# Norm moments one batch further ahead in three stages, and the mix stage's normalization on ScalarE

### What does this kernel compute?

```python
# channel mix (first layer)
h = _layernorm(x, axis=-1) * (1 + cb) + sb
x_prev = shift of h by one token
xr = mu_r * h + (1.0 - mu_r) * x_prev;  xk = mu_k * h + (1.0 - mu_k) * x_prev
r = sigmoid(xr @ W_r.T);  k = xk @ W_k.T
x = x + gb * (r * (square(relu(k)) @ W_v.T))
# rotary stage (second layer)
h = _layernorm(x, axis=-1) * (1 + ca) + sa
q, k, v = split(h @ w_qkv);  q = apply_rotary(q);  k = apply_rotary(k)
# middle stage, after the causal attention
x = x + ga * (attention @ w_out)
h = _layernorm(x, axis=-1) * (1 + cb) + sb
q = h @ Wq + bq;  k = h @ Wk + bk;  v = h @ Wv + bv
```

### Which lines change?

In the mix stage VectorE takes only the moments, of batch b+3 in the step of batch b. GpSimd computes rstd and also shift = -mean * rstd, and ScalarE writes z as x * rstd + shift, of batch b+2, between its Square and its Sigmoid of batch b. In the rotary stage VectorE takes moments(b+3) after the third tile and runs normalize(b+2) after the first; GpSimd's power moves to the end of a batch. In the middle stage the whole chain ahead of the norm moves too: the transposes of the attention output, its projection, the residual and the moments are those of batch b+3, normalize(b+2) stands before them, and GpSimd's two operations for src are set apart, between the low parts. The stages' openings take one more batch before the loop, and their loops are one round or one batch shorter, with the rest written out.

```diff
-            def norm(b):
-                tile = lambda j: k.x[:, b * J + j, :]
-                ln.moments(nc, dve, tile, b)
-                dve.wait_ge(zT_done, b)
-                ln.apply(nc, dve, z, tile, b).then_inc(z_done, 1)
+            def moments(b):
+
+                dve.wait_ge(z_done, b)
+                ln.moments(nc, dve, lambda j: k.x[:, b * J + j, :], b)
...
-            norm(0)
+            for b in range(3):
+                moments(b)
             mix(0)
-            norm(1)
             mix(1)
-            norm(2)
+            moments(3)
             output(0)
-            with dve.Fori(1, B - 2) as b:
+            with dve.Fori(1, B - 3) as b:
                 mix(b + 1)
-                norm(b + 2)
+                moments(b + 3)
                 output(b)
+            mix(B - 2)
+            output(B - 3)
             mix(B - 1)
             output(B - 2)
             output(B - 1)
...
+            def scale_and_shift(b):
+                ln.rsqrt(nc, k, pool, b)
+                nc.gpsimd.tensor_tensor(minus_mean[:], ln.mv[:, :, 0], minus_one[:], ALU.mult).then_inc(mean_done, 1)
+                pool.wait_ge(mean_done, b + 1)
+                pool.wait_ge(ln.rstd_ready, b + 1)
+                nc.gpsimd.tensor_tensor(shift[:], minus_mean[:], ln.rstd[:], ALU.mult).then_inc(shift_done, 1)
+
+            nc.gpsimd.memset(minus_one[:], -1.0).then_inc(one_set, 1)
+            pool.wait_ge(one_set, 1)
             for b in range(3):
-                ln.rsqrt(nc, k, pool, b)
+                scale_and_shift(b)
             gate_r(0)
             with pool.Fori(1, B - 2) as b:
-                ln.rsqrt(nc, k, pool, b + 2)
+                scale_and_shift(b + 2)
                 gate_r(b)
             gate_r(B - 2)
             gate_r(B - 1)
...
-            def activate(b):
+            def normalize(b):
+                act.wait_ge(shift_done, b + 1)
+                act.wait_ge(zT_done, b)
+                for j in range(J):
+                    last = nc.scalar.activation(z[:, j, :], k.x[:, b * J + j, :], ACT.Identity,
+                                                scale=ln.rstd[:, j:j + 1], bias=shift[:, j:j + 1])
+                last.then_inc(z_done, 1)
+
+            def keys(b):
                 act.wait_ge(k_done, b + 1)
                 act.wait_ge(v_done, b)
                 nc.scalar.activation(kT[:], psK[:], ACT.Relu).then_inc(relu_done, 1)
+
+            def square(b):
                 act.wait_ge(relu_done, b + 1)
                 nc.scalar.activation(kT[:], kT[:], ACT.Square).then_inc(sq_done, 1)
+
+            def gate_of(b):
                 act.wait_ge(r_done, b + 1)
                 act.wait_ge(o_done, b)
                 nc.scalar.activation(r[:], psR[:], ACT.Sigmoid).then_inc(sig_done, 1)
 
+            def step(b, ahead=2):
+                keys(b)
+                if ahead > 0:
+                    modulate(b + 1)
+                square(b)
+                if ahead > 1:
+                    normalize(b + 2)
+                gate_of(b)
+
             act.wait_ge(zero_done, 1)
+            normalize(0)
             modulate(0)
-            modulate(1)
-            activate(0)
-            with act.Fori(1, B - 1) as b:
-                modulate(b + 1)
-                activate(b)
-            activate(B - 1)
+            normalize(1)
...
-            def round_(i, last=False):
+            def round_(i, rest=2 * rounds):
                 for p in range(2):
                     b = 2 * i + p
+                    left = rest - p
                     for j in range(J):
-                        if not (last and p == 1):
+                        if left > 1:
                             rotate(b + 1, [j])
                         split(b, p, [j])
-                        if j == 0 and not last:
-                            moments(b + 2)
-                        if j == 1 and not last:
+                        if j == 0 and left > 2:
                             normalize(b + 2)
+                        if j == 2 and left > 3:
+                            moments(b + 3)
 
             for b in range(2):
                 moments(b)
                 normalize(b)
+            moments(2)
             rotate(0, range(J))
             round_(0)
-            with dve.Fori(1, rounds - 1) as i:
+            with dve.Fori(1, rounds - 2) as i:
                 round_(i)
-            round_(rounds - 1, last=True)
+            round_(rounds - 2, rest=4)
+            round_(rounds - 1, rest=2)
...
-            def round_(i, last=False):
+            def round_(i, rest=2 * rounds):
                 for p in range(2):
                     b = 2 * i + p
+                    left = rest - p
                     for j in range(J):
-                        if not (last and p == 1):
+                        if left > 1:
                             add_rotated(b + 1, 1 - p, [j])
-                        if j == 1 and not last:
-                            ln.rsqrt(nc, k, pool, b + 2)
                         low_parts(b, p, [j])
-
-            for b in range(2):
+                        if j == J - 1 and left > 3:
+                            ln.rsqrt(nc, k, pool, b + 3)
+
+            for b in range(3):
                 ln.rsqrt(nc, k, pool, b)
             add_rotated(0, 0, range(J))
...
-            def load(b, p):
+            def load(b):
                 if not (isinstance(b, int) and b == 0):
                     sp.wait_ge(yg_done, b)
                 sp.dma_start(gate[:], k.mrows_dram[2, b].partition_broadcast(P)).then_inc(gate_loaded, 16)
                 sp.dma_start(att[:], k.att_dram[b]).then_inc(att_loaded, 16)
+
+            def load_modulation(b, p):
...
-            load(0, 0)
-            load(1, 1)
-            load(2, 0)
+            load(0)
+            load_modulation(0, 0)
+            load_modulation(1, 1)
+            load(1)
+            load(2)
+            load_modulation(2, 0)
+            load(3)
             with sp.Fori(0, rounds - 2) as i:
                 for p in range(2):
-                    load(2 * i + p + 3, 1 - p)
+                    load(2 * i + p + 4)
+                    load_modulation(2 * i + p + 3, 1 - p)
                     store(2 * i + p, p)
...
+                    pe.wait_ge(hT_done, b - 1)
...
-                pe.wait_ge(aT_done, min(b + 1, 2) if isinstance(b, int) else b + 1)
+                pe.wait_ge(aT_done, max(min(b + 2, B), 2) if isinstance(b, int) else b + 2)
...
-            def round_(i, last=False):
+            def round_(i, rest=B):
                 for p in range(2):
                     b = 2 * i + p
+                    left = rest - p
                     project_v(b, p)
-                    if not (last and p == 1):
+                    if left > 1:
                         transpose_h(b + 1)
                     project_qk(b, p, [0])
-                    if not last:
-                        transpose_attention(b + 2)
+                    if left > 3:
+                        transpose_attention(b + 3)
                     project_qk(b, p, [1])
-                    if not last:
-                        project_out(b + 2)
+                    if left > 3:
+                        project_out(b + 3)
                     project_qk(b, p, [2, 3])
...
+            transpose_attention(2)
+            project_out(2)
...
-            def round_(i, last=False):
+            def round_(i, rest=B):
                 for p in range(2):
                     b = 2 * i + p
+                    left = rest - p
                     add_bias(b, i, p)
-                    split(b, p, [0, 1])
-                    if not last:
-                        residual(b + 2)
-                    split(b, p, [2])
-                    if not last:
+                    split(b, p, [0])
+                    if left > 2:
                         normalize(b + 2)
-                    split(b, p, [3])
+                    split(b, p, [1])
+                    if left > 3:
+                        residual(b + 3)
+                    split(b, p, [2, 3])
...
-            def round_(i, last=False):
+            def round_(i, rest=B):
+                    left = rest - p
+                    low_parts(b, p, [0])
+                    if left > 2:
+                        scale_source(b + 2, i + 1, p)
+                    low_parts(b, p, [1])
+                    if left > 2:
+                        shift_source(b + 2, p)
+                    low_parts(b, p, [2])
+                    if left > 3:
+                        ln.rsqrt(nc, k, pool, b + 3)
+                    low_parts(b, p, [3])
+
+            for b in range(2):
+                ln.rsqrt(nc, k, pool, b)
+                scale_source(b, 0, b)
+                shift_source(b, b)
+            ln.rsqrt(nc, k, pool, 2)
```

(65 more changed lines are left out.)

### What did one profiled run look like?

The page is one execution under the profiler, slowest core; times in us unless marked ns, Lnnn a source line. Parts: engine busy times, 40 slices in busy tenths (PEclk is TensorE's granted clock), DMA queues, the critical chain, the costliest instruction groups (busy, mean ns, idle before and its releaser), DMA issues. The chain is left out here.

```text
span 3941.0 us, 63763 instructions
## 1 busy us (share of the span) xinstructions
PE 3430.1 (87%) x18656; PEld 1933.8 (49%) x18657; DVE 2485.5 (63%) x5517; ACT 1548.6 (39%) x2093; POOL 1090.2 (28%) x1108
## 2 busy tenths in 40 slices
PE   4999997878876999999789879999999754799998
PEld 3666665555543555555455513333333243566665
DVE  2565554875655766676355578888888377344444
ACT  0333331333442555555433426666666521111111
POOL 1355542225561000000055510000000044344444
PEclk7999998998886999999999969999999876899999
DMA  2000000002336333333155662222222185322221
GB/s 89 15 20 20 14 14 12 10 17 89 109 128 113 108 93 91 95 93 94 50 159 188 202 108 87 87 86 85 84 84 74 62 303 196 108 64 64 64 68 45
DMA packets 252831, 344.01 MB, mean 87 GB/s; under 512 B 36258, under 2 KB 214546, under 8 KB 252562
## 3 DMA queue, kind: packets, MB, share of 16 engines
q1 hardware_dynamic: 239826, 302.06, 25.5%
q0 software_dynamic: 9024, 36.86, 2.4%
q10 hardware_dynamic: 3840, 3.15, 0.7%
HBM read 211.66 MB, written 129.74 MB: 87 GB/s over the span
## 5 line engine op out<-in xcount | busy, mean ns | idle before, releaser
L1244 DVE TENSOR_REDUCE full_mx<-full_psS 128x1 f32<-128x512 f32 x1024 | 649.4, 687 | 59.5 <-PE full_psS L1102 57.7
L1200 ACT ACTIVATE full_pT<-full_psT 128x1024 f32<-128x1024 f32 x512 | 496.2, 1022 | 215.8 <-PE full_psT L1124 212.8
L1244 DVE TENSOR_REDUCE causal_mx<-causal_psS 128x1 f32<-128x128 f32 (+3 forms) x1024 | 454.3, 486 | 167.3 <-PE causal_psS L1106 158.2
L1200 ACT ACTIVATE causal_pT<-causal_psT 128x1024 f32<-128x1024 f32 (+3 forms) x512 | 340.9, 705 | 305.2 <-PE causal_psT L1128 302.9
L1102 PE MATMUL full_psS<-full_ks,full_qs 96*128 96x512 bf16 x1024 | 360.7, 397 | 19.7 <-DMA full_ks<-parts_dram 19.5
L1102 PE MATMUL causal_psS<-causal_ks,causal_qs 96*128 96x128 bf16 (+3 forms) x1024 | 289.0, 317 | 29.0 <-DMA causal_ks<-parts_dram 20.5
L1124 PE MATMUL full_psT<-full_qs,full_ks 98*128 98x512 bf16 x1024 | 303.2, 381 | 7.4 <-issue 4.2
L1124 PE MATMUL causal_psT<-causal_qs,causal_ks 98*128 98x512 bf16 (+3 forms) x1024 | 260.4, 308 | 31.9 <-issue 26.7
L1141 PE MATMUL full_psO<-full_pT,full_vp 128*32 128x512 f32 x2048 | 272.7, 605 | 0.2
L1102 PEld LDWEIGHTS full_psS<-full_ks,full_qs 96*128 96x128 bf16 x1024 | 94.3, 97 | 336.0 <-DVE full_mx L1244 235.3
L2112 PE MATMUL exp_psY<-moe_w,exp_hidT 128*128 x1088 | 248.9, 382 | 2.2 <-ACT exp_hidT L2149 1.2
(11 more groups left out here) (259 smaller groups left out, 5891.9 us busy)
## 6 DMA issues: line engine op xcount, KB each, us to landing
exp_rt<-rows_dram SPq DMA_DIRECT2D x68, 386.0 KB, 3.0
parts_dram<-rot_parts SPq DMA_DIRECT2D x16, 1536.0 KB, 6.0
causal_qs<-parts_dram SPq DMA_DIRECT2D x384, 64.0 KB, 2.2
parts_dram<-mid_parts SPq DMA_DIRECT2D x16, 1536.0 KB, 5.9
full_qs<-parts_dram SPq DMA_DIRECT2D x384, 64.0 KB, 2.2
causal_ks<-parts_dram SPq DMA_DIRECT2D x360, 64.0 KB, 2.2
full_ks<-parts_dram SPq DMA_DIRECT2D x360, 64.0 KB, 2.2
x_res<-in_x SPq DMA_DIRECT2D x16, 512.0 KB, 4.1
```

What stands on the lines that cost most here:

```text
L1200: nc.scalar.activation(pT[:, u % 2, 2 * pr:2 * pr + 2, first_q(kt):T], psT[:, pr, :, first_q(kt):T], ACT.Exp, scale=HD ** -0.5).then_inc(e ...
L1244: nc.vector.reduce_max(mx[:, qt, h:h + 1], psS[:, bank(b - 1, False, ("S", n)), 0:seen(qt)], axis=AX.X).then_inc(max_done, 1)
```

### How fast was the old version?

| | |
|---|---|
| Time, median of 3 runs | 3944.62 us (3943.21 to 3944.77) |
| Profiled execution | 3942.76 us, its span 3941.0 us |
| TensorE (PE) busy over the span | 3430.1 us, 87% |
| VectorE (DVE) busy | 2485.5 us, 63% |
| ScalarE (ACT) busy | 1548.6 us, 39% |
| GpSimd (POOL) busy | 1090.2 us, 28% |
| First and last start of the norm's apply, mix / rotary / middle | 652.5 to 854.4 / 880.4 to 1151.5 / 1972.3 to 2241.8 us |

### What did the forecast say?

TensorE was taken as the bound, idle mainly in waits for z. Gains of 88 + 28 us less 18 and 7 gave 91 us, a few more lost to new small waits: 3858 us, range 3838 to 3884.

### What happened to the run time?

About level: a run takes 0.5% more time than it did.

The changed kernel takes 3962.47 us (median of 6 runs, 3958.14 to 3968.43); the kernel before, beside it, 3943.39 us (3939.86 to 3944.77). The ratio is 1.005, 95% interval 1.0037 to 1.0063: slower by half a per cent, where 3858 us was forecast.

The account below looks back on a forecast made before the run.

Parts of the forecast that it names:

- The reading of what bounds the stages: All three stages: TensorE fullest, 87%, 82% and 89% busy; its main idle time one wait per batch for z, 88 us.
- The mix stage: Mix loop: TensorE's 21.4 us wait for z goes, VectorE sheds the apply; period from about 13.5 to near 12 us.
- The rotary stage: Rotary loop: TensorE's 45.0 us wait for z goes, a clock gain comes, some is given back; period near 15, not 18.
- the loss set against it: Rotary stage: VectorE tight, TensorE's first projection waits for the previous batch's last rotate; about 1.2 us per batch, 18 us.
- The second gain, from the clock: Rotary stage: granted clock 0.89 against 1.00 and 0.99 elsewhere; faster transposes and 512-column matmuls give 12 plus 16 us.
- the step that failed: Middle stage: TensorE's 21.7 us wait for z goes, so the period falls from 18.0 to about 16.4 us per batch.
- The way to no gain that was named: Rotary and middle stages: VectorE's order returns each wait at the batch boundary, openings on top; about 3950 us; slower 0.02.
- the 7 us that were set down for all three: Openings of the three stages: made longer by the change, costing perhaps 7 us.
- the sum of 91 us: Whole kernel: 88 us of waits for z plus 28 from the clock, less 18 in rotary and 7 for openings.

### Why was the prediction wrong, and what of it held?

**Main cause.** In the middle stage the change moved GpSimd's scaling of src(b+2) from behind the four low parts of batch b to a place ahead of three of them. (src is a modulated copy of z that the sync queue stores in DRAM; a low part is GpSimd's share of the three-way split of a block of q or k.) That scaling overwrites a buffer whose store is issued late, behind loads that wait for VectorE's gate product, the first half of the residual, and lands some 6 us after. Before, no low part of the batch stood behind it; now the second low part does, then VectorE's fourth rest (its share of the split of the fourth block, which reuses the buffer that the second low part reads), then TensorE's next batch, and with it the next gate product, which releases the next store. The period of the stage became that loop, 25.6 us instead of 18.0, and the stage 107.6 us longer. With the store issued ahead of those loads, in the step of the batch before, and nothing else changed, the kernel took 3851.7 us instead of 3962.5; with GpSimd's two operations put back behind the low parts alone it took 3857.4; with the middle stage wholly as before 3851.5. With the store issued 1.8 us sooner in the loop, the net gain of the link was 1.0 us and the period fell by the same 1.0 us, 3946.7 us in all.

**The reading of what bounds the stages was right.** TensorE was the fullest engine and its repeated idle time was the wait for z, 88 us in three stages. After the change that wait is gone in the middle stage and survives only in the openings of the others.

**The mix stage: right, gain undersized.** Expected was a period near 12 us instead of 13.5; two successive Relus start at 749.70 and 760.91, 11.2 us apart. TensorE's summed busy time per batch, 11.7 us, was taken as the floor. But that sum counts the end of the last matmul before each wait, which runs beside the next start once the wait is gone: in the changed kernel the value projection ends at 757.45 by the profile and the next matmul starts at 757.28. It came to about 11.0 us a batch (174.22 us in 178, at 11.2 us a batch), so 11.7 was no floor. ScalarE wrote z at 593 ns a tile and had the room. Measured gain 29.4 us.

**The rotary stage: right, the loss set against it too large.** 18 us were taken back for a VectorE that would hold up the first projection of each batch; TensorE waited 11.0 us in all for the rotate, and the period fell from 18.1 to 13.9 us (first to last apply, 853.0 to 1060.9, over 15) where 15 was estimated. The second gain, from the clock, came as argued, but smaller than its 28 us: the granted clock rose from 0.89 to 1.00, the transposes went from 385 to 292 ns, the 512-column matmuls from 659 to 605 ns. The 28 us were mean times multiplied by counts, and neighbouring matmuls overlap; over the whole stage TensorE's busy time in these two groups fell by 9.5 and 13.1 us, 22.6 in all. Measured gain 61.6 us.

**The middle stage: the step that failed.** "The middle stage should go from 18.0 to about 16.4 us per batch" took the wait for z off TensorE's time and set no new wait against it. That the change also moves GpSimd's two operations for src ahead was known, but what they wait for was not followed: the condition on the store of src two batches back, and where the sync queue issues that store. The period became 25.6 us instead of 16.4. The kernel before already showed the risk: the scaling waited for the store 11 times, 5.9 us in all, at the very end of GpSimd's step. Here a wait that small, on an operation behind which nobody stood, meant no slack at all, and not a cheap wait.

**The size of the loss.** TensorE's wait for VectorE's rest came to 89.4 us, 67.7 more than the 21.7 us for z. The clock added to it: in a batch the granted clock was 1.00 in the transposes, then TensorE stood for 6.8 us, and it was 0.50 in the next 4 us, the lower of the two levels, 1.2 GHz:

```profile
core 0: us, PE busy (x) PEld busy (x) DVE busy (x) ACT busy (x) POOL busy (x), PEclk, DMA share, GB/s
...
2051.40:2052.50 1.10, 1.05 (x9) 0.80 (x7) 0.00 (x0) 0.00 (x0) 0.00 (x0) 1.00 1.05 418
2052.50:2059.30 6.80, 0.00 (x1) 0.00 (x1) 0.81 (x2) 0.02 (x1) 4.36 (x3) 0.68 0.20 81
2059.30:2063.30 4.00, 4.00 (x7) 1.83 (x8) 1.08 (x1) 2.20 (x4) 3.92 (x5) 0.50 0.00 0
```

So the 512-column matmuls with Wq took 824 ns on average, against this group of the kernel before:

```profile
L1438 PE MATMUL mid_psQ<-mid_hT,mid_wq 128*128 128x512 f32 x128 | 59.9, 593 | 0.0
```

That is 27.5 us more busy time (87.4 less 59.9). These two make 95 of the 107.6 us; the transposes of the attention output, which come next at the low clock, add 6.4 us of busy time. The clock fell because of the wait: it was 0.99 again in the stage's loop with the store moved ahead of the loads. This agrees with the Trainium skill, "TensorE: Matmul & The Clock Gate", section "HAM oscillation — how this bites in real kernels": a wait repeated in each pass of a loop lets each pass start at the lower clock. The rotary stage shows the reverse, where the wait and the low clock vanished together.

**The way to no gain that was named** put the loss at the batch boundary of the rotary and middle stages, with TensorE stalled at a low clock, about 3950 us. For the middle stage the place was right and the time near, but that is luck: the mechanism, VectorE's order, was not the one. It got next to no chance.

**Without the loop, the middle stage still gained less than expected.** With the store moved ahead of the loads it takes 317.5 us against 322.8 before, where some 24 us were hoped for (1.6 us in each of 15 periods). The times of the whole kernel don't show even that: 3851.7 us so, and 3851.5 with the middle stage wholly as before. Its period is 17.1 us (first to last apply, 257.1 us over 15): TensorE still waits about 0.55 us a batch for the fourth rest and 0.4 for ScalarE's two copies. In the timeline the residual's sum, which VectorE does beside GpSimd's shift of src, takes 2.13 us instead of 1.23, and the moments, the third and the fourth rest follow it; that it makes the fourth rest late is read from this order and not tested. The opening is 10.6 us longer: from the stage's first transposes to the first high part of q it takes 45.3 us instead of 34.7, and from there to the last high part 253.5 us instead of 269.2. So this opening alone takes more than the 7 us that were set down for all three, and the mix stage's first transposes came 1.6 us later besides.

**That the sum of 91 us comes near the gain without the loop is luck.** With the store moved the kernel is 90 us faster than before, and its 3851.7 us lie in the range that was forecast. But the mix and the rotary stage alone gave 91.0 us where about 76 were forecast ahead of the openings (21.4, and 45 + 28 - 18), and the middle stage gave 5 instead of 22.

### What carries over to other kernels?

Before moving an operation forward in an in-order program, list every wait that stands in it, not only the operand that the move is about: the reuse of its output buffer counts as much, and its release may come from a queue that is itself waiting. An operation at the end of a step that already waits a few tenths of a microsecond, as the scaling did here, has no slack; put ahead of others, it makes all of them wait for the same event. And where one queue issues both a load that waits for late work and a store of early work, issue the store first.

### What did the runs show of the hardware?

- **A wait in the sync queue holds back unrelated transfers behind it.** src(b) had been ready for more than a batch, yet its store went out only after the loads ahead of it, 3.1 us after the product that released them. The Trainium skill, "DMA: Bandwidth & Descriptors", section "Anatomy of one DMA — SWDGE (gpsimd) path", says where such a wait is made: DMA engines don't wait on semaphores, any such wait is made on the issuing sequencer before dispatch. The sync queue's order here agrees with it: with the store ahead of the loads the same bytes took 111 us less.
- **The time of one and the same store differed with its place in the queue.** Issued ahead of the modulation rows and the store of v, the 512 KB of src took 6.4 us until GpSimd went on, against 5.6 us when issued behind them. Nearly half of the 1.8 us of the earlier issue went there. The medians from issue to landing were 5.9 us in the changed kernel, 6.4 with the store sooner, 6.7 with it ahead of the loads and 6.9 in the kernel before, where it also stood last. What sets it was not separated.
- **VectorE's apply by a mean and a rate per row is slowed beside GpSimd's products.** Where it ran beside GpSimd's work on src, its 128x256 tiles took 1105 ns on average, against 617 ns in the loop of the changed kernel; the medians are 410 and 408 ns, so some tiles take very long and the others nothing extra. In one batch GpSimd's 2.35 us shift starts at 2000.17 and the first tile at 2000.19, and this tile takes 2.48 us; the second takes 1.24 us beside a low part of 1.20 us, and the other two take 0.40 each. The Trainium skill, "SBUF — State Buffer", section "Terms", has VectorE and GpSimd share a pair of ports that one of them holds for a whole instruction. The trace agrees with such blocking, though no run here separates it from other causes.
